# Head B's exponential of ten score tiles a chunk moves from ScalarE to VectorE and GpSimd

### Which function is being tuned?

```python
q, k, v = heads(layernorm(x) @ w_qkv)
q, k = rope(q), rope(k)
attn = softmax(q @ k.T * 64 ** -0.5)
x = x + merge(attn @ v) @ w_proj + b_proj
y = layernorm(x)
gates = softmax of the two best of y[:, 0, :] @ Wr.T
x = x + y + sum over experts of gates[e] * ((y @ A[e].T) @ Bw[e].T)
```

### Which lines change?

In the first 7 head pairs each chunk gets five units of two tiles each, at steps b and b+2 for b in 2, 13, 24, 36 and 48. In those ten steps ScalarE takes the exponential of head A's 512 columns alone. For head B, VectorE adds a bound to the scores, clamps at zero and writes them as 32-bit integers whose bits are an fp32 number (the lift); splits fraction and exponent; GpSimd squares the fraction; and VectorE mixes, multiplies and finishes a polynomial of fourth degree, 1024 columns (both tiles) at a time. The scores carry a factor from the cosine and sine tables for this, and ScalarE's exponential a smaller scale. Head B's value products of a unit's two tiles follow 12 and 13 steps after its second tile. In the diff steps are numbered through the whole kernel. A row of the input, xc, is loaded again late, since the space that it had early holds the unit's buffers. The core of the diff:

```diff
+SCALE = 1024.0 * math.sqrt(math.log2(math.e))
+UNIT = math.log(2.0) / 2.0 ** 23
+EXP_B, EXP_C, EXP_D, SHIFT = 30.14165919, -17.98628765, 586.44729564, -6.46937994
+EXP_ONE = (127.0 + SHIFT) * 2.0 ** 23
+FRACTION, ONE, EXPONENT = 0x7FFFFF, 0x3F800000, 0x7F800000
...
+UNIT_AT = (2, 13, 24, 36, 48)
+GAP = 2
+UNITS = [(ch * KT + b, ch * KT + b + GAP)
+         for ch in range((HP - 1) * NQC) for b in UNIT_AT]
+LIFT = {x: 2 * u + i for u, pair in enumerate(UNITS) for i, x in enumerate(pair)}
+SPLIT = {x1 - 2: u for u, (_, x1) in enumerate(UNITS)}
+MIX = {x1 + 1: u for u, (_, x1) in enumerate(UNITS)}
+PROD = {x1 + 2: u for u, (_, x1) in enumerate(UNITS)}
+FULL = {x1 + 3: u for u, (_, x1) in enumerate(UNITS)}
+LATE = {x1 + 12 + i: (u, i) for u, (_, x1) in enumerate(UNITS) for i in range(2)}
...
+            def square_fractions(u):
+                e.wait_ge(fractions, u + 1)
+                wait_pos(e, multiplied, u)
+                m = em.bitcast(F32)
+                e.tensor_tensor(out=ey[:], in0=m[:], in1=m[:], op=ALU.mult
+                                ).then_inc(squares, 1)
...
+                for J in range(STEPS * h, STEPS * h + STEPS):
+                    for name in DONE[J]:
+                        if name[0] in ("K", "Q"):
+                            rotate(h + 1, name[0], name[2])
+                    if J in SPLIT:
+                        square_fractions(SPLIT[J])
...
+                if J - 2 in LIFT:
+                    e.wait_ge(lifted, LIFT[J - 2] + 1)
...
-                for ab in range(2):
+                for ab in range(1 if J in LIFT else 2):
...
+            def late_outputs(u, half):
+                h, r = divmod(UNITS[u][half], STEPS)
+                kt = r % KT
+                e.wait_ge(finished, u + 1)
+                for j in range(4):
+                    i = e.matmul(
+                        OA[1][:, j * 65:(j + 1) * 65],
+                        PD[:, half * 512 + j * 128:
+                           half * 512 + (j + 1) * 128],
+                        Vb[h % 2][:, kt * VW + 65:kt * VW + 130],
+                        start=False, stop=False, skip_group_check=True)
+                i.then_inc(late_done, 1)
...
+                if J in LATE:
+                    late_outputs(*LATE[J])
...
+            def lift(x):
+                n = LIFT[x]
+                h, r = divmod(x, STEPS)
+                qc = r // KT
+                if r < 8:
+                    e.wait_ge(mb_done, h + 1)
+                e.wait_ge(s_done, x + 1)
+                wait_pos(e, finished, n // 2)
+                e.tensor_scalar(
+                    out=ei[:, n % 2 * 512:n % 2 * 512 + 512],
+                    in0=S[x % 2][:, 512:1024], scalar1=Bd[h % 2][:, qc:qc + 1],
+                    scalar2=0.0, op0=ALU.add, op1=ALU.max
+                    ).then_inc(lifted, 1)
+            def split_bits(u):
+                e.wait_ge(lifted, 2 * u + 2)
+                e.tensor_scalar(out=em[:], in0=ei[:], scalar1=FRACTION,
+                                scalar2=ONE, op0=ALU.bitwise_and,
+                                op1=ALU.bitwise_or).then_inc(fractions, 1)
+                e.wait_ge(fractions, u + 1)
+                e.tensor_scalar(out=ei[:], in0=ei[:], scalar1=EXPONENT,
+                                scalar2=None, op0=ALU.bitwise_and
+                                ).then_inc(exponents, 1)
+            def mix(u):
+                e.wait_ge(squares, u + 1)
+                m = em.bitcast(F32)
+                e.scalar_tensor_tensor(out=m[:], in0=ey[:], scalar=EXP_C,
+                                       in1=m[:], op0=ALU.add, op1=ALU.add
+                                       ).then_inc(mixed, 1)
+            def multiply(u):
+                e.wait_ge(mixed, u + 1)
+                m = em.bitcast(F32)
+                e.scalar_tensor_tensor(out=m[:], in0=ey[:], scalar=EXP_B,
+                                       in1=m[:], op0=ALU.add, op1=ALU.mult
+                                       ).then_inc(multiplied, 1)
+            def finish(u):
+                e.wait_ge(multiplied, u + 1)
+                e.wait_ge(exponents, u + 1)
+                wait_pos(e, late_done, 2 * u)
+                m, x = em.bitcast(F32), ei.bitcast(F32)
+                e.scalar_tensor_tensor(out=PD[:], in0=m[:], scalar=EXP_D,
+                                       in1=x[:], op0=ALU.add, op1=ALU.mult
+                                       ).then_inc(finished, 1)
...
+                if J + 2 in LIFT:
+                    lift(J + 2)
...
+                if J in SPLIT:
+                    split_bits(SPLIT[J])
+                if J in MIX:
+                    mix(MIX[J])
+                if J in PROD:
+                    multiply(PROD[J])
+                if J in FULL:
+                    finish(FULL[J])
...
-                e.activation(out=PT[J % 4][:], in_=S[J % 2][:], func=AF.Exp,
-                             bias=Mb[h % 2][:, qc:qc + 1], scale=LAM
-                             ).then_inc(exp_done, 1)
+                w = 512 if J in LIFT else 1024
+                e.activation(out=PT[J % 4][:, 0:w], in_=S[J % 2][:, 0:w],
+                             func=AF.Exp, bias=Mb[h % 2][:, qc:qc + 1],
+                             scale=UNIT).then_inc(exp_done, 1)
```

More of the change, by code:

```diff
@@ L1 @@
 import contextlib
+import math
 import ml_dtypes
@@ L14 @@
 BF = ml_dtypes.bfloat16
+I32 = mybir.dt.int32
 LAM = 0.125
 EPS = 1e-5
+SCALE = 1024.0 * math.sqrt(math.log2(math.e))
[3 more added lines that the diff above has]
+FRACTION, ONE, EXPONENT = 0x7FFFFF, 0x3F800000, 0x7F800000
 C, H, TPC, G, NB, E, R, D = 1024, 16, 2048, 4, 2, 8, 64, 64
@@ L264, in build_fused @@
             "s_done", "exp_done", "o_done", "recip", "o_free"))
+        lifted, fractions, exponents, squares = (sem(n) for n in (
+            "lifted", "fractions", "exponents", "squares"))
+        mixed, multiplied, finished, late_done = (sem(n) for n in (
+            "mixed", "multiplied", "finished", "late_done"))
         xr_done, xcb_done = sem("xr_done"), sem("xcb_done")
+        d_xcb = sem("d_xcb")
         t_tr, t_ev, p_mm, p_add = (sem(n) for n in (
@@ L286, in build_fused @@
         sel_s, wrT_s = T("sel_s", [E, NE * 128], F32), T("wrT_s", [128, CH * E], F32)
-        xc_s, g_s = T("xc_s", [1, C], F32), T("g_s", [1, C], F32)
         xln0, o0f = T("xln0", [128, CH], BF16), T("o0f", [128, HP], BF16)
         Mb = [T(f"Mb{i}", [128, 8], F32) for i in range(2)]
+        Bd = [T(f"Bd{i}", [128, 8], F32) for i in range(2)]
         kn, m6, m5 = T("kn", [2, NG], F32), T("m6", [2, 8], F32), T("m5", [2, 8], F32)
@@ L308, in build_fused @@
         cls_s = T("cls_s", [128, CH], F32)
+        with contextlib.ExitStack() as pe:
+            ei = pe.enter_context(nc.sbuf_tensor("ei", [128, 1024], I32))
+            em = pe.enter_context(nc.sbuf_tensor("em", [128, 1024], I32))
+            ey = pe.enter_context(nc.sbuf_tensor("ey", [128, 1024], F32))
+            PD = pe.enter_context(nc.sbuf_tensor("PD", [128, 1024], BF16))
+        xc_s, g_s = T("xc_s", [1, C], F32), T("g_s", [1, C], F32)
         xl1 = T("xl1", [128, C], BF16)
@@ L627, in gpsimd_program @@
                     e.dma_start(out=wp_s[:], in_=wproj).then_inc(d_wp, 16)
[L628 to L631, removed]
+                for J in range(STEPS * h, STEPS * h + STEPS):
[4 more added lines that the diff above has]
+                        square_fractions(SPLIT[J])
+            e.wait_ge(finished, len(UNITS))
+            e.dma_start(out=xc_s[:], in_=xc).then_inc(d_xcb, 16)
             group_used(e, HP * NG - 1)
@@ L664, in gpsimd_program @@
                 biased(tt)
-            e.wait_ge(d_xc, 16)
+            e.wait_ge(d_xcb, 16)
             e.tensor_tensor(out=xc_s[:], in0=xc_s[:], in1=bpb[0:1, :],
@@ L1224, in q0_take @@
                 e.tensor_scalar(out=q0bd[hp % 2][:], in0=hsel_s[:],
-                                scalar1=q0c[:, 0:1], scalar2=None,
-                                op0=ALU.mult).then_inc(q0_done, 1)
+                                scalar1=q0c[:, 0:1], scalar2=SCALE,
+                                op0=ALU.mult, op1=ALU.mult
+                                ).then_inc(q0_done, 1)
                 e.wait_ge(q0_done, hp + 1)
@@ L1240, in bounds @@
                 e.tensor_scalar(out=m5[:, 0:5], in0=m6[:, 1:6],
-                                scalar1=m6[:, 0:1], scalar2=None, op0=ALU.mult
+                                scalar1=m6[:, 0:1], scalar2=2.0 ** -40,
+                                op0=ALU.mult, op1=ALU.mult
                                 ).then_inc(bnd_in, 1)
@@ L1692, in bound_log @@
                 e.wait_ge(a_seq, na)
-                e.mul(Mb[hp % 2][:, 0:5], bqe[:, 0:5], -LAM
+                e.activation(out=Bd[hp % 2][:, 0:4], in_=bqe[:, 0:4],
+                             func=AF.Copy, bias=EXP_ONE,
+                             scale=-LAM * 2.0 ** 23)
+                e.mul(Mb[hp % 2][:, 0:5], bqe[:, 0:5], -LAM * math.log(2.0)
```

(14 more changed lines are left out.)

### What does the profiler show before the change?

How to read it: one execution, slowest core, us unless ns; L and a number is a source line. 1 busy time by engine, 2 the same in 40 slices (tenths; PEclk the granted TensorE clock), 3 DMA queues, 4 the chain that set the end, 5 groups by cost and what they waited for, 6 DMA issues and landing times.

```text
span 2446.8 us, 68126 instructions; the slowest of 8 cores (2439.2 to 2446.8 us)
## 1 busy us (share of the span) xinstructions
PE 2256.9 (92%) x25937; PEld 1135.4 (46%) x25937; DVE 752.4 (31%) x1701; ACT 2301.2 (94%) x2433; POOL 486.8 (20%) x395
## 2 busy tenths in 40 slices
PE   5998999999999999999999999999999889898998
PEld 2444444444444444444444444444444445444444
DVE  5885322223222322132222322232213212134425
ACT  6987999999999999999999999999999999998982
POOL 2221311122111211131112211121113113112020
PEclk9999999999999999999999999999999999999999
DMA  8997443334333433324332432333334432200012
GB/s 253 272 276 221 132 139 119 101 96 132 117 103 94 133 120 111 109 84 156 110 110 82 138 126 92 88 108 119 120 122 121 154 105 82 51 27 27 36 36 104
DMA packets 101073, 289.18 MB, mean 118 GB/s; under 512 B 26507, under 2 KB 34829, under 8 KB 83734
## 3 DMA queue, kind: packets, MB, share of 16 engines
q1 hardware_dynamic: 96438, 265.43, 33.6%
q0 software_dynamic: 4320, 19.40, 3.6%
HBM read 255.20 MB, written 40.08 MB: 121 GB/s over the span
## 4 chain that ended last, share of the span: by engine, by line
ACT 45%; PE 39%; issue 11%; DVE 2%; ACTq 1%; DMA 1%; SPq 0%; POOL 0%; DVEq 0%; POOLq 0%
ACT PT L1746 42%; PE O L831 12%; PE S L811 11%; PE PR L694 4%; PE VP L739 2%; PE PR L1000 2%; PE PR L850 1%; ACT PT L1639 1%; PE PR L884 1%; DMA x<-xb 1%; ACTq L433 1%; ACT xg L1663 1%; PE PR L703 1%; PE PTX L730 1%; DVE t L1204 1%
## 5 line engine op out<-in xcount | busy, mean ns | idle before, releaser
L1746 ACT ACTIVATE PT<-S,Mb 128x1024 bf16<-128x1024 f32 x2048 | 2084.2, 1173 | 35.9 <-PE S L814 31.6
L811 PE MATMUL S<-Qb,Kb 64*128 64x512 bf16 x2048 | 778.4, 380 | 110.3 <-ACT PT L1746 79.5
L831 PE MATMUL O<-Vb,PT 128*128 128x65 bf16 x16384 | 855.7, 195 | 3.5 <-DVE oqm L1328 2.5
L831 PEld LDWEIGHTS O<-Vb,PT 128*128 128x128 bf16 x16384 | 612.6, 98 | 463.9 <-issue 463.9
L814 PE MATMUL S<-Qb,Kb 64*128 64x512 bf16 x2048 | 795.2, 388 | 0.0
L598 POOL TENSOR_TENSOR t<-sh,sin 128x512 f32<-128x512 f32 x160 | 203.1, 1269 | 1491.0 <-DVE sh L1198 1469.2
L811 PEld LDWEIGHTS S<-Qb,Kb 64*128 64x128 bf16 x2048 | 189.4, 93 | 605.2 <-issue 585.1
L694 PE MATMUL PR<-xg,wkq 128*128 128x512 bf16 x1280 | 428.5, 383 | 1.8 <-ACT xg L1663 1.3
L1198 DVE LOAD_MASK_SELECT sh<-PR x160 | 2.2, 14 | 811.0 <-PE PR L694 802.4
L1000 PE MATMUL PR<-wp_s,xg 128*128 128x256 bf16 x1024 | 183.2, 272 | 16.1 <-DVE t L1204 15.8
L814 PEld LDWEIGHTS S<-Qb,Kb 64*128 64x128 bf16 x2048 | 189.7, 93 | 0.0
(11 more groups left out here) (172 smaller groups left out, 1167.2 us busy)
## 6 DMA issues: line engine op xcount, KB each, us to landing
xg<-xscr SPq DMA_DIRECT2D x112, 1024.0 KB, 6.1
x<-xb SPq DMA_DIRECT2D x64, 512.0 KB, 6.8
cos<-cosK SPq DMA_DIRECT2D x112, 256.0 KB, 5.5
sin<-sinK SPq DMA_DIRECT2D x112, 256.0 KB, 5.6
xscr<-xg SPq DMA_DIRECT2D x16, 1024.0 KB, 6.5
Vb<-vscr SPq DMA_DIRECT2D x28, 520.0 KB, 8.0
xres<-xb POOLq DMA_DIRECT2D x16, 512.0 KB, 3.9
out<-xp SPq DMA_DIRECT2D x16, 512.0 KB, 2.6
```

The source lines that it names most:

```text
L811: e.matmul(s[:, 0:512], k[0:64, kt * 128:(kt + 1) * 128], q[0:64, qc * 512:(qc + 1) * 512], start=True, stop=True, tile_position=(0, 0))
L831: i = e.matmul(OA[ab][:, j * 65:(j + 1) * 65], PT[J % 4][:, ab * 512 + j * 128: ab * 512 + (j + 1) * 128], Vb[h % 2][:, kt * VW + ab * 65: ...
L1746: e.activation(out=PT[J % 4][:], in_=S[J % 2][:], func=AF.Exp, bias=Mb[h % 2][:, qc:qc + 1], scale=LAM).then_inc(exp_done, 1)
```

### What were the times without the change?

| what | before |
|---|---|
| time, median of 3 runs (lowest to highest) | 2447.28 us (2446.78 to 2447.58) |
| span of the profiled execution, slowest core | 2446.8 us (cores: 2439.2 to 2446.8) |
| ScalarE busy | 2301.2 us, 94% |
| TensorE busy | 2256.9 us, 92% |
| VectorE busy | 752.4 us, 31% |
| GpSimd busy | 486.8 us, 20% |
| chain that ended last | ScalarE 45%, TensorE 39%, issue 11%, VectorE 2% |
| granted TensorE clock, both dies | 0.994 |

### What was predicted before the run?

ScalarE's 1024-wide exponentials were taken to set the pace, with TensorE close behind. 2447 us less 75 us gained from half exponentials plus 45 us of bank stalls gave 2417 us, range 2365 to 2465 us.

### Faster or slower?

Change in run time: +5.8%.

The changed kernel takes 2588.57 us (median of five runs), against 2447.28 us; the ratio is 1.0578, with a 95% interval from 1.0562 to 1.0593. It is slower by about 141 us.

A forecast was written before the change was run, and what follows sets the result against it.

The forecast's parts named there:

- A half exponential saves 0.45 us, 126 us in all.: ScalarE, 280 exponentials in 7 head pairs cut from 1024 to 512 columns: about 0.45 us each, 18 us a head pair.
- 75 us of it count, as TensorE alone needs 235 us of a head pair's 259.: TensorE's score and some 280 unevenly spread side products a head pair need 179 + 56 us, so 75 of 126 us gained.
- the prediction's count of side products: TensorE, counted from the code: some 280 side products of 512 columns a head pair, at 0.20 us each.
- VectorE gets about 6 us a unit, 850 us.: VectorE's seven operations a unit: two lifts of about 0.67 us, five passes of 0.6 to 1.2 us; 140 units.
- 70 stalls of 0.6 us cost 45 us.: Key projection's bank, emptied by VectorE before the value projection starts: about half the units stall there, 45 us lost.
- The strongest way to the other side, 140 stalls of 0.7 us, 2470 us.: Each of 140 units stalls TensorE by 0.7 us: 98 us, more than the 75 us gain; slower had chance 0.26.

### Why was the prediction wrong?

The prediction said 2417 us, faster with a chance of 0.66, from a gain of 75 us and a loss of 45 us; the kernel took 2588.57 us, outside the range of 2365 to 2465 us. **The main cause is that the polynomial's long passes and the 2.3 us of GpSimd's square together fill VectorE's in-order queue, and everything else in that queue, the emptying of TensorE's banks and the lifts that free the score tiles, comes late.** With passes and square cut to 64 columns the kernel took 0.9944 of the time before, with either one whole 0.9948 (square) or 1.0145 (passes), and with both 1.0578. Neither explains the loss by itself.

- *A half exponential saves 0.45 us, 126 us in all.* Right: 1127 against 701 ns, 0.43 us, 119 us.
- *75 us of it count, as TensorE alone needs 235 us of a head pair's 259.* Mis-sized. With the short exponentials alone, and VectorE's and GpSimd's part left out after the first unit, the gain was 27 us. TensorE then had 61% of the chain of waits, ScalarE 26%. Before the change the two engines were within a few per cent of each other (busy 92% and 94%), and the prediction's count of side products is an average over steps that are not alike; which steps kept the other 48 us was not looked into. The ceiling of this change, as its products are ordered, was thus about 1%.
- *VectorE gets about 6 us a unit, 850 us.* Too little: 7.36 us a unit, and 1014.8 us more busy time. The passes with two SBUF inputs took 1.35 to 1.47 us on average; where GpSimd was not at work they took 1.23 us, beside its rotations 2.1 to 2.3 us. The Trainium skill, in "SBUF — State Buffer", section "Who interferes with whom", says that a VectorE instruction with two SBUF inputs contends with a GpSimd instruction that reads SBUF, and that the loser waits for the other's whole instruction. The trace agrees: at 836.57 us of the changed kernel the mix began 0.24 us into a rotation step of 1.45 us and took 2.29 us.
- *70 stalls of 0.6 us cost 45 us.* (The product is 42.) This is the step that failed: it put the whole loss at one place, a projected bank that VectorE must empty before TensorE goes on. The added work cost 169 us (2589 us, less the 2420 us without it). At the place named, TensorE's waits rose by 50 us, from 15.8 to 65.8 us; that this is near 45 us is partly luck, as they were 59 waits of 1.1 us, where there had been 23 of 0.7 us. What the prediction put at nothing is the rest. TensorE's waits for lifts went from none to 42.6 us, for banks of values to 14.4 us, and all its waits for VectorE to 152.9 us, against 33.1 us with the added work left out: 120 us more. And TensorE was busy 56 us longer with the same 25937 matmuls, at a mean granted clock of 0.968 against 0.993. The two make 176 us, where the profiled spans differ by 171 us. ScalarE's wait for scores went from 31.6 to 208.3 us.
- Behind that step lies what the prediction took without saying it: that the queue is free again after each stall, so that one unit holds up one bank. With VectorE's passes cut to 64 columns this was so. With whole passes it was not: in the stretch of the changed steps VectorE is busy 1466 of 2020 us, and stands 122 us for the square and 127 us for scores to lift: 85% taken, in an order that is fixed, so that a delay is still there at the next bank or lift. With mix, multiply and finish put two steps later in VectorE's order, and nothing left out, the bank's wait more than halved, the lift's tripled, and the kernel took 1.0715 of the time before.
- *The strongest way to the other side, 140 stalls of 0.7 us, 2470 us.* The right side, but too small, as it too counts one stall a unit at one place. It also left out that a stop of TensorE can cost more than its length: after a stop of 2.57 us the granted clock was 0.50 (1.2 of 2.4 GHz) for some 6 us, and score products took 0.60 in place of 0.39 us. The 56 us above are an estimate of the clock's part of the 169 us, as the ends of matmuls are modelled; it was not measured by itself.

Two things stay open. With the square not awaited, the kernel came to 1.047, so leaving out the wait gave back 26 us, where a square cut to 64 columns gave back 106 us; the rest can't be divided here between the mix that is held while the square runs and what follows from it. And whether fewer units would leave the queue enough room to win was not tried; the most to be had at ten tiles is 27 us.

### What carries over to other kernels?

Before moving work from the busiest engine, find what the next engine leaves: cutting the exponential alone, with nothing put in its place, brought 27 of 119 us. Count an in-order helper engine by what each period takes of its queue, standing included, and with the durations that its passes have beside the engine that holds them up; its average load (31% before the change, 68% after) says little. Another engine's step that such a queue stands waiting for can cost nothing while there is room (0.04%, with GpSimd's square whole and VectorE's passes cut to 64 columns) and 4.3% once the queue is full (passes whole), so two costs measured apart may not be added.

### What did the runs show of the hardware that was not expected?

VectorE and GpSimd hold each other up both ways: GpSimd's rotation step of 512 columns took 1.27 us by itself and 2.00 us beside VectorE's passes, and a square of 64 columns, 0.29 us behind narrow passes, took 0.73 us on average when VectorE's whole second split ran beside it. That split has one tensor input and still delayed GpSimd. So it did with the square whole: 2.33 us on average beside the whole split, 1.90 us beside a narrow one. A VectorE mix that did not await the square took up to 2.92 us in place of 1.2 us.
